# Weight loads moved over stage ends, and ternary thresholds taken one weight at a time, in an eight-core two-layer macaron kernel

### What does this kernel compute?

```python
x = x + 0.5 * L0_ffn(layernorm(x))   # ffn0a: 3 cycles of a coupling net 1024-1024-512-256-1
x = x + L0_attn(layernorm(x))        # attn0: one head of 1024, causal
x = x + 0.5 * L0_ffn(layernorm(x))   # ffn0b
x = x + 0.5 * L1_ffn(layernorm(x))   # ffn1a: ternary W_fc (4096x1024), gelu, layernorm, ternary W_proj
x = x + L1_attn(layernorm(x))        # attn1: 16 heads, rotary, causal
x = x + 0.5 * L1_ffn(layernorm(x))   # ffn1b

def absmean(W):                      # both ternary weights
    gamma = mean(abs(W)) + 1e-6
    return sign(W / gamma) * minimum(round(abs(W / gamma)), 1)
```

### What does the change do?

1. attn0: the load of Wq and Wk is issued in ffn0a, once the last group's second layer of the last cycle is multiplied, and the fold "g" and its evictions stand at the end of ffn0a instead of behind attn0's first two layernorm statistics.
2. attn0: each ternary weight has its own sum, threshold and comparisons. The threshold of W_fc is taken in front of group 0's mask; the 64 comparisons are spread as 13, 13, 20 and 18 over groups 0 to 3. ScalarE issues the loads for its sums itself, through three buffers; the comparisons of W_fc use two others, those of W_proj all five.
3. ffn1a: the column sums stand behind group 0's first product, and so does the wait for the projection's weight.
4. attn1: the q weight is loaded once the last first product of ffn1a is done, the first input and the k and v weights after the last group's sums; the output weight is loaded once into eight buffers.
5. ffn1b: W_fc is loaded on GpSimd's queue when the last group's v is done in attn1.

```diff
+    def pool_a0_early(self):
+        G.wait_ge(s["f0h2mm"].sem, s["f0h2mm"].at("a", 11, 3))
+        self.pool_a0_weights("qk")
 ...
     def q_share(self, t):
-        return (0, 0, 28, 22)[t]
+        return (13, 13, 20, 17)[t]
 ...
     def pe_a0(self):
         self.pe_a0_xst(0)
         self.pe_a0_xst(1)
-        self.pe_a0_fold("g")
 ...
             self.pe_a0_scores(t)
+            if t == 0:
+                self.pe_a0_qfin(0)
 ...
+    def act_a0_absload(self, n):
+        S.dma_start(self.sb[f"qst{n % 3}"], self.q_src(n)).then_inc(*s[f"qla{n % 3}"].dma(n))
 ...
         for i in range(16):
             self.act_a0_ring(sb["a0Wvo"][...], "v", i)
-            if i >= 8:
+            if i == 1:
+                for n in range(3):
+                    self.act_a0_absload(n)
+            elif i >= 2:
                 self.act_a0_abs()
+                if i < 4:
+                    self.act_a0_abs()
 ...
     def sp_a0(self):
-        for n in range(128):
+        for n in range(64, 128):
+            if n == 96:
+                Q.wait_ge(s["qabs"].sem, s["qabs"].at(63))
+            if 66 <= n < 96:
+                Q.wait_ge(s["qout"].sem, s["qout"].at(n - 2))
+            elif n >= 99:
+                Q.wait_ge(s["qout"].sem, s["qout"].at(n - 5))
 ...
     def dve_a0(self):
         self.dve_a0_norm(0)
+        self.dve_a0_qfin(0)
         for t in range(NGRP):
-            if t >= 2:
-                self.dve_quant((10, 14)[t - 2])
+            self.dve_quant((0, 0, 3, 10)[t])
             self.dve_a0_mask(t)
             if t + 1 < NGRP:
-                if t == 2:
-                    self.dve_quant(14)
+                self.dve_quant(13)
                 self.dve_a0_norm(t + 1)
             self.dve_a0_out(t)
             if t == 1:
-                self.dve_a0_qfin()
+                self.dve_a0_qfin(1)
         self.dve_quant(128 - self.a0n["V"])
 ...
+    def pool_a1_early(self):
+        G.wait_ge(s["f1fc"].sem, s["f1fc"].at("a", 3, 31))
+        G.dma_start(sb["a1wq"], ...)
+        for sig in ("f1gs", "f1accs", "f1q"):
+            G.wait_ge(s[sig].sem, s[sig].at("a", 3, 15))
+        G.wait_ge(s["f1st0"].sem, s["f1st0"].at("a", 0))
+        G.dma_start(sb["a1xn"], ...)
+        for w in "kv":
+            G.dma_start(sb["a1w" + w], ...)
 ...
     def pe_ffn1(self, call):
         self.pe_ffn1_xstat(call, 0)
-        if call == "a":
-            self.pe_ffn1_cols()
 ...
             if t == 0:
                 T.wait_ge(s["f1wp"].sem, s["f1wp"].at(call))
                 if call == "a":
-                    T.wait_ge(s["cwev"].sem, s["cwev"].at(3))
+                    self.pe_ffn1_cols()
 ...
     def pe(self):
         self.pe_ffn0("a")
+        self.pe_a0_fold("g")
         self.fence(T, "ffn0a")
```

More of the change, by code:

```diff
@@ L154, in __init__ @@
         names = ["rg", "a1c", "a1cs0", "a1cs1", "a1xs0", "a1xs1", "a1xs2", "a1xs3", "a1xl0", "a1xl1", "a1xl2", "a1xl3", "a1x",
-                 "a1wo0", "a1wo1", "a1wo2", "a1wo3", "a1wo4", "a1wo5", "a1rw", "a1pj", "a1sq", "a1ro", "a1rt", "a1nb", "a1nba", "a1sc", "a1exp", "a1msk", "a1pv",
+                 "a1wo", "a1rw", "a1pj", "a1sq", "a1ro", "a1rt", "a1nb", "a1nba", "a1sc", "a1exp", "a1msk", "a1pv",
                  "a1ln", "a1rr", "a1cp", "a1ov", "lx_b", "lx_sq", "lx_st", "lx_row", "lx_var", "lx_inv", "lx_n",
@@ L283, in alloc @@
         at("a0wo", [128, NCH, D], BF16, off=r1 + 48 * K)
-        at("a0G", [128, NCH, D], BF16, off=r1 + 64 * K)
-        at("a0Wvo", [128, NCH, D], BF16, off=r1 + 80 * K)
+        at("a0G", [128, NCH, D], BF16, off=r1 + 80 * K)
+        at("a0Wvo", [128, NCH, D], BF16, off=r1 + 64 * K)
         at("a0wq", [128, NCH, D], BF16, off=r1 + 96 * K)
@@ L294, in alloc @@
             at(f"qout{i}", [128, 1024], FP8, off=r1 + (164 + i) * K)
-        for i in range(4):
-            at(f"qst{i}", [128, 1024], F32, off=r1 + (144 + 4 * i) * K)
+        for i, o in enumerate((144, 148, 152, 156, 170)):
+            at(f"qst{i}", [128, 1024], F32, off=r1 + o * K)
         at("a0junk", [128, 1024], BF16, off=r1 + 166 * K)
@@ L310, in alloc @@
         at("gs", [128, 32, GRP], BF16, off=r1 + 56 * K)
-        at("wcols", [128, 32, 4], BF16, off=r1 + 56 * K)
+        at("wcols", [128, 32, 4], BF16, off=so["a1tri"])
         at("wfcq", [128, NCH, 4096], FP8, off=r1 + 88 * K)
@@ L321, in alloc @@
         at("bvst", [1, D], F32, off=r1)
[L322 to L325, removed]
+        for w, o in (("q", 0), ("k", 88), ("v", 104)):
+            at("a1w" + w, [128, NCH, D], BF16, off=r1 + o * K)
+        at("a1k", [128, NCH, SEQ], BF16, off=r1 + 16 * K)
+        at("a1v", [128, 16, D], BF16, off=r1 + 48 * K)
         for i in range(2):
@@ L333, in alloc @@
             at(f"a1P{i}", [128, 2, GRP], BF16, off=r1 + (174 + 2 * i) * K)
-        for i, o in enumerate((144, 146, 148, 168, 170, 172)):
+        for i, o in enumerate((80, 82, 84, 86, 120, 122, 124, 126)):
             at(f"a1wo{i}", [128, NCH, 128], BF16, off=r1 + o * K)
@@ L904, in sp_a0, with q_slot, q_src @@
         Q.dma_start(sb["tri"], d["tri"].ap()).then_inc(*s["a0tri"].dma())
-        for n in range(128):
[L906 to L912, removed]
+        for n in range(64, 128):
[5 more added lines that the diff above has]
+                Q.wait_ge(s["qout"].sem, s["qout"].at(n - 5))
+            k = self.q_slot(n)
+            Q.dma_start(sb[f"qst{k}"], self.q_src(n)).then_inc(*s[f"qld{k}"].dma(n))
+    def q_slot(self, n):
+        if n < 64:
+            return n % 3
+        return 3 + n % 2 if n < 96 else (n - 96) % 5
+    def q_src(self, n):
+        w, c, m0 = self.q_piece(n)
+        return self.d[("wfcT", "wprT")[w]].rearrange("(c p) m -> p c m", p=128)[:, c, m0:m0 + 1024]
     def q_piece(self, n):
@@ L917, in q_piece, with pool_a0_weights @@
         return (0, k // 4, (k % 4) * 1024) if k < 32 else (1, k - 32, 0)
+    def pool_a0_weights(self, names):
+        s, G, sb, d = self.s, self.G, self.sb, self.d
+        for w in names:
+            G.dma_start(sb["a0w" + w], d["l0w" + w].rearrange("(c p) m -> p c m", p=128)).then_inc(*s["a0w" + w].dma())
+    def pool_a0_early(self):
+        s, G = self.s, self.G
+        G.wait_ge(s["f0h2mm"].sem, s["f0h2mm"].at("a", 11, 3))
+        self.pool_a0_weights("qk")
     def pool_a0(self):
         s, G, sb, d = self.s, self.G, self.sb, self.d
-        for w in "qkvo":
-            G.dma_start(sb["a0w" + w], d["l0w" + w].rearrange("(c p) m -> p c m", p=128)).then_inc(*s["a0w" + w].dma())
+        self.pool_a0_weights("vo")
         src = d["xs_a"].rearrange("(c p) t -> p c t", p=128)
@@ L1003, in pe_a0_norm @@
             T.wait_ge(s["a0mx"].sem, s["a0mx"].at(t - 1))
-        if t == 3:
-            T.wait_ge(s["qfin"].sem, s["qfin"].at("mean"))
+        if t in (1, 3):
+            T.wait_ge(s["qfin"].sem, s["qfin"].at("mean", t // 2))
         for c in range(NCH):
@@ L1062, in pe_a0_pv, with pe_a0_qfin @@
             j.then_inc(*s["a0pv"].up(t, m))
-    def pe_a0_qfin(self):
+    def pe_a0_qfin(self, w):
         s, T, sb = self.s, self.T, self.sb
-        T.wait_ge(s["qfin"].sem, s["qfin"].at("sum"))
-        T.matmul(self.pb[7][:, 0:2], sb["ones_sq_f32"], sb["qt8"][:, 0:2], start=True, stop=True).then_inc(*s["qfinmm"].up())
+        T.wait_ge(s["a0mx"].sem, s["a0mx"].at(2 * w))
+        T.wait_ge(s["qfin"].sem, s["qfin"].at("sum", w))
+        T.matmul(self.pb[7][:, w:w + 1], sb["ones_sq_f32"], sb["qt8"][:, w:w + 1], start=True, stop=True).then_inc(*s["qfinmm"].up(w))
     def pe_a0(self):
@@ L1086, in pe_a0 @@
             if t == 1:
-                self.pe_a0_qfin()
+                self.pe_a0_qfin(1)
     def act_a0_xsq(self, t):
@@ L1110, in act_a0_ring @@
         S.activation(dst, self.a0_ring(n), AF.Copy).then_inc(*s["a0gev"].up(*key))
+    def act_a0_absload(self, n):
+        s, S = self.s, self.S
+        S.dma_start(self.sb[f"qst{n % 3}"], self.q_src(n)).then_inc(*s[f"qla{n % 3}"].dma(n))
     def act_a0_abs(self):
@@ L1118, in act_a0_abs @@
         self.a0n["abs"] += 1
-        S.wait_ge(s[f"qld{n % 4}"].sem, s[f"qld{n % 4}"].at(n))
-        i = S.activation(sb["a0junk"], sb[f"qst{n % 4}"], AF.Abs, accum_out=sb["gacc"][:, n:n + 1])
+        if n and n + 2 < 64:
+            S.wait_ge(s["qabs"].sem, s["qabs"].at(n - 1))
+            self.act_a0_absload(n + 2)
+        S.wait_ge(s[f"qla{n % 3}"].sem, s[f"qla{n % 3}"].at(n))
+        i = S.activation(sb["a0junk"], sb[f"qst{n % 3}"], AF.Abs, accum_out=sb["gacc"][:, n:n + 1])
         if n:
@@ L1145, in act_a0_v @@
             self.act_a0_ring(sb["v_tm"][:, 4 * t + i // 2, (i % 2) * 512:(i % 2) * 512 + 512], "vt", t, i)
-            self.act_a0_abs()
             if t < 2:
+                self.act_a0_abs()
                 self.act_a0_abs()
@@ L1166, in act_a0 @@
     def act_a0(self):
-        sb = self.sb
+        s, S, sb = self.s, self.S, self.sb
         self.act_a0_xsq(0)
@@ L1171, in act_a0 @@
         self.act_a0_xinv(1)
[L1172 to L1175, removed]
```

(79 more changed lines are left out.)

### Where does the old version spend its time?

One profiled execution on the slowest core, in us unless ns is written; L12 is line 12 of the kernel. 1 busy time (PEld: TensorE's weight loads), 2 busy tenths in 40 slices (PEclk: granted clock), 3 DMA queues, 4 the chain that ended last, 5 costly groups with the idle time before them and its releaser, 6 DMA issues.

```text
span 3211.5 us, 34470 instructions; the slowest of 8 cores (3186.2 to 3211.5 us)
## 1 busy us (share of the span) xinstructions
PE 2393.5 (75%) x11480; PEld 1007.0 (31%) x11480; DVE 1570.7 (49%) x2383; ACT 1295.2 (40%) x1823; POOL 90.7 (3%) x129
## 2 busy tenths in 40 slices
PE   3888228777530789519999996778777884999998
PEld 1333113233210333204444442322222221444443
DVE  3427923025564544846567545535233111755754
ACT  2438224752100436505225313546466882522531
POOL 0000000001111000000000000000000000000000
PEclk8999669889765899859999997889889997999999
DMA  6001392865567210270101006350500126210100
GB/s 140 27 27 45 113 209 81 266 204 179 173 193 175 46 53 1 110 229 3 53 1 53 27 22 118 37 96 1 79 14 1 21 34 152 78 53 1 53 27 27
DMA packets 153805, 258.43 MB, mean 80 GB/s; under 512 B 41379, under 2 KB 68131, under 8 KB 153636
## 3 DMA queue, kind: packets, MB, share of 16 engines
q1 hardware_dynamic: 93268, 194.36, 19.1%
q0 software_dynamic: 60368, 61.87, 10.9%
HBM read 234.19 MB, written 58.72 MB: 91 GB/s over the span
## 4 chain that ended last, share of the span: by engine, by line
PE 53%; DMA 15%; DVE 14%; ACT 9%; issue 7%; SPq 1%; DVEq 0%; ACTq 0%; POOLq 0%; POOL 0%
PE pbig L1810 14%; PE pb L1826 9%; PE pbig L1826 5%; ACT a1P L1563 5%; PE pb L1415 4%; PE pbig L461 3%; PE pbig L464 3%; PE pb L1505 2%; DMA xs_a<-a1xr 2%; DMA wfcq_d<-qout 2%; DMA a0xt<-xs_a 2%; PE pb L1457 2%; DMA cn<-cn_w 2%; PE pbig L1485 1%; DMA wprq_d<-qout 1%
## 5 line engine op out<-in xcount | busy, mean ns | idle before, releaser
L1810 PE MATMUL pbig<-lnx,wfcq 128*128 128x512 bf16 x2048 | 447.2, 381 | 8.4 <-DVE lnx L1922 8.4
L1563 ACT ACTIVATE a1P<-pbig,a1neg 128x1024 bf16<-128x1024 f32 (+1 forms) x320 | 308.7, 983 | 205.5 <-PE pbig L1485 202.3
L1810 PEld LDWEIGHTS pbig<-lnx,wfcq 128*128 128x128 fp8e4 x2048 | 201.1, 98 | 253.2 <-issue 14.1
L1826 PE MATMUL pb<-gs,wprq 128*128 128x512 bf16 x1280 | 280.2, 379 | 0.0
L1878 ACT ACTIVATE g<-pbig 128x512 bf16<-128x512 f32 x256 | 152.1, 597 | 149.9 <-PE pbig L1810 149.7
L1505 PE MATMUL pb<-a1P,a1v 128*64 128x512 bf16 (+3 forms) x640 | 124.3, 376 | 111.8 <-ACT a1P L1563 51.8
L1955 DVE TENSOR_TENSOR accq<-accq,gsq 128x1024 f32<-128x1024 f32 x120 | 146.9, 1224 | 56.2 <-ACT gsq L1865 55.9
L1826 PEld LDWEIGHTS pb<-gs,wprq 128*128 128x128 fp8e4 x1280 | 125.2, 98 | 153.7 <-issue 4.6
L1826 PE MATMUL pbig<-gs,wprq 128*128 128x512 bf16 x768 | 169.7, 379 | 0.0
L461 PE MATMUL pbig<-xn,cn 128*128 128x512 bf16 x512 | 128.1, 395 | 54.8 <-DVE xn L739 33.8
L1950 DVE TENSOR_TENSOR accs<-accs,g 128x1024 f32<-128x1024 f32 x120 | 146.2, 1218 | 0.0
(11 more groups left out here) (265 smaller groups left out, 3691.3 us busy)
## 6 DMA issues: line engine op xcount, KB each, us to landing
qst<-wfcT SPq DMA_DIRECT2D x64, 512.0 KB, 4.9
qst<-wprT SPq DMA_DIRECT2D x64, 512.0 KB, 4.7
xs_a<-f0fx SPq DMA_DIRECT2D x8, 2048.0 KB, 6.9
xt<-xs_a SPq DMA_DIRECT2D x8, 2048.0 KB, 9.0
f0fx<-xT SPq DMA_DIRECT2D x4, 2048.0 KB, 10.5
a0xt<-xs_a SPq DMA_DIRECT2D x4, 2048.0 KB, 20.8
a0xr<-xs_a POOLq DMA_DIRECT2D x4, 2048.0 KB, 11.3
xs_b<-a0xr POOLq DMA_DIRECT2D x4, 2048.0 KB, 10.0
```

The lines of the kernel that those rows point to most:

```text
L1563: S.activation(sb[f"a1P{i % 4}"][:, :, o:GRP], src, AF.Exp, bias=sb["a1neg"][:, t % 2, p:p + 1], scale=0.125).then_inc(*s["a1exp"].up(i))
L1810: i = T.matmul(fcb[m % 3], sb["wfcq"][:, c, m * 128:(m + 1) * 128], lnx[:, c, :], start=(c == 0), stop=(c == 7))
L1826: i = T.matmul(prb[m % 3], sb["wprq"][:, c, m * 128:(m + 1) * 128], sb["gs"][:, c, :], start=(c == 0), stop=(c == 31))
```

### How long did it take before?

| | |
|---|---|
| time, median of 3 executions | 3209.75 us (3209.23 to 3214.36) |
| profiled execution, its own time | 3213.08 us |
| its span (slowest core; all cores 3186.2 to 3211.5) | 3211.5 us |
| PE busy | 2393.5 us, 75% |
| DVE busy | 1570.7 us, 49% |
| ACT busy | 1295.2 us, 40% |
| DMA moved | 258.43 MB, mean 80 GB/s |

### Faster or slower?

The edit saved 3.2% of the run time.

Against the kernel before, the changed kernel has a ratio of 0.9682 (95% interval 0.9651 to 0.9712), which is 0.0318 x 3212.06 = 102 us. The profiled execution took 3113.83 us, its span is 3112.2 us, where it was 3211.5 us.

The account below looks back on a forecast made before the run. TensorE was taken to wait for loads at stage starts and for VectorE in the first attention's second half; 3210 - 104 = 3106 us, less 14 us for the clock, gave 3092 us, 3050 to 3135 us 8 times in 10.

Parts of the forecast that it names:

- Comparisons moved out of the second half: First attention: 26 comparisons moved into groups 0 and 1 save 94 us, these groups grow some 50; net about 45 us.
- Both reasons that the prediction gave for the price: Groups 0 and 1: comparisons stand before the next maximum and output; DMA already moves 209 GB/s, with ScalarE's sums loading beside.
- Start of the first attention: Input waits 34.19 us behind four weight loads, fold "g" keeps 18.77 us: 30 us off, perhaps 5 back in the stage before.
- First ternary feed-forward: Its start loses the 24.21 us load of the projection's weight; layernorm remains, column sums only move: about 12 us gained.
- Second attention: Its start loses most of the 33.23 us wait for the q weight, less its own layernorm: 20 us gained.
- Last stage: The last stage gains about 2 us.
- TensorE's clock: Clock granted higher where idle time goes (0.53 in the idle tail), worth perhaps 14 us more.
- The sum: Whole kernel: 45 + 30 - 5 + 12 + 20 + 2 = 104 us, giving 3106 us before the clock's term.
- The way to the other side: Early comparisons take 7 us each, 182 us where 94 are saved; fold outlasts its stage; about 3303 us; slower 0.03.

### Why was the prediction right?

The main cause of the measured outcome, 102 us faster, is the first attention: it takes 545.1 us instead of 600.5. The largest gain there is the comparisons of the ternary weights spread over all four query groups. With only their places put back, the kernel took 3164.4 us (ratio 0.987 instead of 0.9682), and the stage 53 us more. The second attention gave 38 us, the start of the first ternary feed-forward 11.

- **Comparisons moved out of the second half, +94 us and -50 us, net 45.** Right in the mechanism, a little low in the size. VectorE's 64 comparisons cost 130 us of work and 98 us of waiting for store buffers, about 3.6 us each. 26 of them in groups 0 and 1 cost 35 us there and save 89 later: 54 us net. Both reasons that the prediction gave for the price show on the chain, one in each group. In group 0 it is the shared DMA: the comparisons' loads run beside those of ScalarE's sums (279 GB/s moved, 246 before), 69% of the chain is the sums' loads, and ScalarE's loads of 512 KB took 7.5 us at the median, 4.4 us with the comparisons late. In group 1 it is VectorE's program: its maximum for the next group stands behind the comparisons, and 43% of the chain is their stores.
- **A missing term: the sums.** The prediction had nothing for the sums of |W| that were moved forward: 16 instead of 8 beside the Wv·Wo fold, 32 instead of 24 in its whole stretch, through three buffers instead of four. That stretch grew from 87 to 108 us, also with the comparisons late (107.5 us). ScalarE, which evicts the fold's results, was busy 9 us longer there, waited 28 us for the pieces to sum where it had waited 12, and stood 5.9 us until the last input tile was normalised, before it could issue the first of these loads. Its waits for TensorE, some 10 us before, were gone. In groups 0 and 1 another 9 us were lost: without any comparison there they still took 57 and 67 us, 51 and 64 before. A fourth buffer alone gave back 10.6 of the stretch's 21 us, and 17 us in the stage. By the Trainium skill, DMA: Bandwidth & Descriptors, section "Issuing engines are not separate DMA queues", transfers issued from several engines run on the same 16 DMA engines and interleave, so ScalarE's own queue should buy no bandwidth. The trace agrees: in the fold's stretch a load of 512 KB took 5.4 us at the median from ScalarE, 5.8 us from SyncE before, at 192 and 183 GB/s.
- **Start of the first attention, -30 us, and 5 back in the stage before.** The size was right (-31.5 and +6.8 us), one reason was not. The prediction put the 34 us wait for the input at the stage's start down to the four weight loads. It is the wait for the second of two input tiles that are loaded together, and with two weight loads gone it was still 35 us. What fell was the third tile's wait, from 24.4 to 7.9 us. With the fold put back and the weights left early, the start took 89.6 us, between 105.4 and 73.9: 16 us each. The stage before grew because the fold's weight takes 38.5 us to land, and the fold's 30 us can only then begin.
- **First ternary feed-forward, -12 us.** Measured -11: its first product starts 28.7 us into the stage instead of 48.5, and the column sums (6.5 us), now behind that product, and somewhat slower products beside the projection weight's load take 9 us back.
- **Second attention, -20 us.** Undersized; measured -38. The 33.23 us wait for the q weight is indeed worth about 19 us: with those loads put back at the start the stage took 19.4 us more (15 as a mean over all cores). The other 19 us the prediction did not have. The output weight is loaded once instead of once per group, and its strips no longer share the DMA with the residual's stores at the changes of group: the two changes that are on the chain took 29.0 and 29.1 us before, 19.8 and 19.9 after. With the reloads put back they took 27.0 and 34.0 us.
- **Last stage, -2 us.** Measured -1.9.
- **TensorE's clock, -14 us.** Did not come. The granted clock rose from 0.884 to 0.900 in the mean of the slowest core, yet TensorE's busy time went from 2393.5 to 2406.0 us for the same matmuls. In the first attention, with the fold "g" counted in, it rose by 19.6 us (347.2 to 366.9); its v products took 454 ns each, 415 before, and beside the Wv·Wo fold the granted clock fell from 0.87 to 0.83. In the second attention the busy time fell by 5.8 us. So the mean over the whole span, which also counts idle time, rose, while the matmuls of the first attention became slower.
- **The sum.** Without the clock's term it was 104 us, and 102 came: that is luck, because errors cancelled. The sums' 30 us were missing on one side, the reloads' 19 us and 9 us more from the comparisons on the other. The clock's 14 us then took the forecast to 3092 us (a ratio of 0.963), 15 and 22 us below the two times measured.
- **The way to the other side**, 7 us for each early comparison, did not happen: 26 of them cost 35 us of stage time.

### What carries over to other kernels?

Before a piece of side work is moved into a gap, list what stands behind it in each engine's own program and what loads beside it: here 26 pieces put into idle time still cost 40% of what they saved. A weight that is reloaded per group costs more than its wait shows, since it lengthened the small transfers on the chain (stores of 256 KB took 4.1 to 9.5 us instead of 2.3 to 5.7); look at the durations of the chain's transfers, not only at who waited for the weight. When a part is undone for an experiment, look for what the undoing adds: twice here it brought a wait or a queue position that the original never had.

### What did the runs show that was not expected?

- The second input tile of the first attention took 35 us to land with four and with two weight loads issued beside it (34.19, 35.01 and, with the fold late, 34.73 us). The third took 24.4 us with four and 7.9 us with two. When it was issued, two of the four weights were still under way (they landed 58 and 71 us after their issue); of the two, the last had landed after 40 us, just before. So the number of loads queued behind did not count in these runs, and what was in flight at the same time did. No run left out all of them.
- The loads for the sums: with three buffers ScalarE waited 75 us, with four 46 us, and with three but no comparisons in groups 0 and 1 47 us. The two were alike in that count, but not in time: taking the comparisons out shortened group 0 by 19 us, the buffer by 4.
- One wait for all eight strips of the reloaded output weight made TensorE wait 19.1 us in three places, and a wait for each strip removed all of it. The stage took 776.0 and 774.5 us: 19 us of idle time gone, 1.5 us gained. The count of a wait is not its price; the transfers of the residual on the chain stayed.
